# A graph network of four residual layers: the second convolution's product in three split float32r terms, the first norm's scale and shift on ScalarE, and another order on all engines

**Trace summary.** How to read it: one execution, slowest core, us unless ns; L and a number is a source line. 1 busy time by engine, 2 the same in 40 slices (tenths; PEclk the granted TensorE clock), 3 DMA queues, 4 the chain that set the end, 5 groups by cost and what they waited for, 6 DMA issues and landing times.

```text
span 673.8 us, 15026 instructions
## 1 busy us (share of the span) xinstructions
PE 640.9 (95%) x3420; PEld 518.0 (77%) x3420; DVE 592.5 (88%) x2485; ACT 461.3 (68%) x1492; POOL 293.5 (44%) x483
## 2 busy tenths in 40 slices
PE   5999999999999999999999999999999999999972
PEld 3778878878788877878888877877888788888751
DVE  4689999999999989999999999999999999998863
ACT  3356767767776767767776777777767777777753
POOL 2244434544444444544545444454544434453221
PEclk9999999999999999999999999999999999999995
DMA  8220301112030211202122120211213021200001
GB/s 296 83 95 2 85 28 48 63 48 95 1 107 36 80 64 47 95 1 80 64 57 85 45 98 1 80 63 49 95 29 114 1 79 64 80 1 32 1 1 63
DMA packets 18087, 41.44 MB, mean 61 GB/s; under 512 B 4304, under 2 KB 4816, under 8 KB 18000
## 3 DMA queue, kind: packets, MB, share of 16 engines
q1 hardware_dynamic: 18000, 40.48, 18.1%
HBM read 32.05 MB, written 8.42 MB: 60 GB/s over the span
## 4 chain that ended last, share of the span: by engine, by line
PE 87%; DVE 6%; issue 4%; POOL 1%; ACT 1%; DMA 1%; DVEq 0%; SPq 0%; POOLq 0%; ACTq 0%
PE bank_conv L442 17%; PE bank_l L442 16%; PE bank_sh L436 9%; PE bank_agg L436 8%; PE bank_l L413 6%; PE bank_l L431 4%; PE bank_l L436 4%; PE bank_conv L413 4%; PE bank_l L414 4%; PE bank_l L416 4%; PE bank_conv L416 4%; PE bank_conv L414 4%; PE bank_adj L406 2%; PE bank_adj L486 1%; DVE x L690 1%
## 5 line engine op out<-in xcount | busy, mean ns | idle before, releaser
L442 PE MATMUL bank_l<-wl,ax_t 128*128 128x256 f32 x512 | 130.7, 397 | 1.2 <-ACT ax_t L580 0.7
L442 PE MATMUL bank_conv<-w_centred,sh_t 128*128 128x256 f32 x512 | 125.7, 388 | 0.9 <-ACT sh_t L575 0.9
L1021 POOL TENSOR_TENSOR rstd_l<-var_eps_l,minus_half 128x1 f32<-128x1 f32 x192 | 108.7, 575 | 14.8 <-ACT squares_l L614 9.7
L442 PEld LDWEIGHTS bank_conv<-w_centred,sh_t 128*128 128x128 f32 x512 | 92.0, 189 | 24.1 <-ACT sh_t L575 14.2
L442 PEld LDWEIGHTS bank_l<-wl,ax_t 128*128 128x128 f32 x512 | 87.4, 190 | 23.4 <-ACT ax_t L580 15.4
L1046 POOL TENSOR_TENSOR xt_lo<-xt_in,xt_hi 128x256 fp32r<-128x256 f32 x64 | 47.9, 749 | 116.3 <-ACT xt_hi L551 116.3
L1014 POOL TENSOR_TENSOR var_eps_l<-mean_var_l,eps_col 128x1 f32<-128x1 f32 x64 | 19.2, 299 | 135.8 <-DVE mean_var_l L673 135.8
L575 ACT ACTIVATE sh_t<-bank_sh 128x512 f32<-128x512 f32 x64 | 38.2, 597 | 57.0 <-PE bank_sh L436 57.0
L436 PEld LDWEIGHTS bank_sh<-s_scaled,h 128*128 128x128 f32 x512 | 63.6, 191 | 14.6 <-DVE s_scaled L838 12.0
L1021 POOL TENSOR_TENSOR rstd_l1a<-var_eps_l1a,minus_half 128x1 f32<-128x1 f32 x64 | 42.1, 657 | 70.3 <-ACT squares_l1a L614 69.4
L436 PE MATMUL bank_sh<-s_scaled,h 128*128 128x128 f32 x512 | 70.5, 281 | 2.1 <-DVE w_centred L725 1.0
(11 more groups left out here) (109 smaller groups left out, 1681.0 us busy)
## 6 DMA issues: line engine op xcount, KB each, us to landing
x_in<-in_x_nodes SPq DMA_DIRECT2D x16, 512.0 KB, 4.3
out_x<-out_st SPq DMA_DIRECT2D x16, 512.0 KB, 4.8
xt_in<-in_x_feats SPq DMA_DIRECT2D x15, 512.0 KB, 3.3
a_in<-in_adj_rows SPq DMA_DIRECT2D x16, 256.0 KB, 2.7
at_in<-in_adj_cols SPq DMA_DIRECT2D x16, 256.0 KB, 2.9
deg_row<-degrees_dram SPq DMA_DIRECT2D x15, 256.0 KB, 3.9
w_raw<-in_w_t SPq DMA_DIRECT2D x2, 512.0 KB, 6.4
w_raw<-in_w_t SPq DMA_DIRECT2D x2, 256.0 KB, 3.3
```

Of the source, the lines that this page charges most:

```text
L442: mm = pe.matmul(psum[:, 0:F], chunk(stationary, c), w[:, c], start=(c == 0), stop=(c == n - 1))
L1021: pool.tensor_tensor(rstd[n][:, r:r + 1], var_eps[n][:, r:r + 1], minus_half[:], ALU.pow).then_inc(rstd_ready[n], 1)
```

**Starting point.**

| What | Before |
| --- | --- |
| time, median of 3 runs (range) | 678.36 us (677.0 to 679.38) |
| the profiled execution's own time / its span | 675.69 us / 673.8 us |
| TensorE busy, share | 640.9 us, 95% |
| VectorE busy, share | 592.5 us, 88% |
| ScalarE busy, share | 461.3 us, 68% |
| GpSimd busy, share | 293.5 us, 44% |
| mean granted TensorE clock | 0.986 of full speed |
| two steps' starts on TensorE (adjacency, 400.40 and 410.16) | 9.76 us apart |
| weight load, mean of one, of conv2's product | 189 ns |
| ScalarE norm of l3 (out_st) / its shift_std, mean of one | 610 ns / 294 ns |
| PE, waits on other engines of over 1 us | 6.8 on w_lo, 5.9 on att_t, 3.2 on wh, 1.5 on y, 1.4 on x, 1.0 on w_centred |

**Reference program.**

```python
x = _layernorm(x + _L0_gnn_ref(x, adj, L0_gnn_W), axis=-1)
x = _layernorm(x + _L1_gnn_ref(x, adj, W1, b1, gamma, beta, W2, b2), axis=-1)
x = _layernorm(x + _L2_gnn_ref(x, adj, L2_gnn_W, L2_gnn_b), axis=-1)
x = _layernorm(x + _L3_gnn_ref(x, adj, L3_gnn_W, L3_gnn_a), axis=-1)

def _L0_gnn_ref(x, adj, W):
    agg = adj @ x / max(sum(adj), 1e-6)
    return relu(concat([x, agg]) @ W.T)
def _L1_gnn_ref(x, adj, W1, b1, gamma, beta, W2, b2):
    h = relu(hypergraph_conv(x, adj, W1, b1))    # 256 -> 512 features
    h = layer_norm(h, gamma, beta)
    return hypergraph_conv(h, adj, W2, b2) + x   # 512 -> 256 features
def hypergraph_conv(x, adj, W, b):
    H = (adj != 0); w = adj[0]
    return 1/(H @ w) * (H @ (1/H.sum(0) * (H.T @ (x @ W.T)))) + b
def _L2_gnn_ref(x, adj, W, b):
    return adj @ (x @ W + b) / sum(adj)
def _L3_gnn_ref(x, adj, W, a):
    Wh = x @ W
    e = leaky_relu(Wh @ a[:256] + (Wh @ a[256:]).T, 0.2)
    attention = softmax(where(adj > 0.5, e, -9e15), axis=1)
    return elu(attention @ Wh)
```

**Modification.** The output of conv2's aggregation is rounded to float32r by ScalarE (`round_sh`), and VectorE subtracts that from the PSUM bank to get the rest (`split_sh`). The weights are split in the same way once. The product then takes twelve float32r matmuls per graph, in `split_product`, in place of four float32 ones. The norm of l0 moves from VectorE (`l0_norm` with `norm_apply`) to ScalarE (`shift_norm`, `scale_shift`). The stages of all four engines stand in another order and with other lags. Declarations and some bank conditions are left out here.

```diff
@@ -445,7 +452,7 @@
 
             def conv1_aggregate(g):
                 made(pe, normed["l0"], g)
-                bank_free(g, z_split, ax_kept, -2)
+                bank_free(g, z_split, ax_kept, -3)
                 made(pe, adj_kept, g)
                 aggregate(bank_agg, x1[:, g % 2], adj_sb[:, g % 8, 0:P], KT, sx_done)
 
...
@@ -460,24 +467,28 @@
 
             def conv2_aggregate(g):
                 made(pe, normed["l1a"], g)
-                freed(pe, sh_kept, g, 1)
+                freed(pe, sh_split, g, 1)
                 if g == 0:
                     pe.wait_ge(rows_kept, 1)
                 aggregate(bank_sh, h[:, g % 2], s_scaled[:, g % 2], HT, sh_done)
 
             def conv2_product(g):
-                made(pe, sh_kept, g)
+                r = g % 2
+                made(pe, sh_split, g)
                 freed(pe, y_ready["l1b"], g, 1)
-                product(bank_conv2, sh_t[:, g % 2], w2_centred, HT, conv2_done)
+                if g == 0:
+                    pe.wait_ge(w2_split, 1)
+                split_product(bank_conv2[:, 0:F], [chunk(sh_hi[:, r], c) for c in range(HT)],
+                              [chunk(sh_lo[:, r], c) for c in range(HT)], w2_hi, w2_lo, conv2_done)
 
             def l2_aggregate(g):
                 made(pe, normed["l1b"], g)
-                bank_free(g, ax_kept, z_split, 1)
+                bank_free(g, ax_kept, z_split, 2)
                 aggregate(bank_agg, x2[:, g % 2], an_t[:, g // GROUP % 2, g % GROUP], KT, ax_done)
 
             def l2_product(g):
                 made(pe, ax_kept, g)
-                bank_free(g, y_ready["l2"], ax3_kept, -1)
+                bank_free(g, y_ready["l2"], ax3_kept, -2)
                 product(bank_l2, ax_t[:, g % 2], wl2, KT, l2_done)
 
             def l3_sources(g):
...
@@ -497,23 +508,23 @@
                 product(bank_l3, ax3_t[:, g % 2], wl3, KT, l3_done)
 
             def step(s):
-                stage_begun(l0_project, s, 1)
-                stage(l3_aggregate, s, 5)
+                stage(adjacency, s, 1)
+                stage(l3_aggregate, s, 6)
+                stage(l0_aggregate, s, 1)
+                stage(l3_sources, s, 5)
+                stage(conv2_aggregate, s, 3)
                 stage(l2_aggregate, s, 4)
-                stage(adjacency, s, 0)
-                stage(l3_product, s, 5)
-                stage(l2_product, s, 4)
-                stage(conv2_aggregate, s, 3)
-                stage(conv1_aggregate, s, 2)
-                stage(l0_aggregate, s, 1)
-                stage(conv2_product, s, 3)
-                stage(l3_sources, s, 4)
                 stage(conv1_product, s, 2)
                 if s == 2:
                     constant_rows()
+                stage(l2_product, s, 4)
+                stage(l3_product, s, 6)
+                stage(conv2_product, s, 3)
+                stage_begun(l0_project, s, 0)
+                stage(conv1_aggregate, s, 1)
             l0_project(0)
             first_degree_rows()
-            run(step, 0, 5)
+            run(step, 0, 6)
 
 
         @block.scalar
...
@@ -569,10 +580,14 @@
                 act.activation(h[:, r], u[:, r], ACT.Relu, accum_out=y_sum["l1a"][:, r:r + 1])\
                     .then_inc(h_relu, 1)
 
-            def keep_sh(g):
+            def round_w2():
+                act.wait_ge(rows_kept, 1)
+                act.activation(w2_hi[:], w2_centred[:], ACT.Copy).then_inc(w2_rounded, 1)
+
+            def round_sh(g):
                 made(act, sh_done, g)
                 freed(act, conv2_done, g)
-                act.activation(sh_t[:, g % 2], bank_sh[:], ACT.Copy).then_inc(sh_kept, 1)
+                act.activation(sh_hi[:, g % 2], bank_sh[:], ACT.Copy).then_inc(sh_rounded, 1)
 
             def keep_ax(g):
                 made(act, ax_done, g)
...
@@ -615,47 +630,61 @@
                                bias=mean_shift[n][:, r, 1:2],
                                accum_out=var_eps[n][:, r:r + 1]).then_inc(var_eps_ready[n], 1)
 
-            def shift_l3(g):
-
-                r = g % 2
-                made(act, rstd_ready["l3"], g)
-                act.activation(shift_std[:, r:r + 1], mean_shift["l3"][:, r, 0:1], ACT.Copy,
-                               scale=rstd["l3"][:, r:r + 1]).then_inc(shift_std_ready, 1)
+            def shift_norm(g, n):
+
+                r = g % 2
+                made(act, rstd_ready[n], g)
+                act.activation(shift_std[n][:, r:r + 1], mean_shift[n][:, r, 0:1], ACT.Copy,
+                               scale=rstd[n][:, r:r + 1]).then_inc(shift_std_ready[n], 1)
+
+            def scale_shift(g, n, dst):
+                r = g % 2
+                act.activation(dst, Y[n][:, r], ACT.Identity, scale=rstd[n][:, r:r + 1],
+                               bias=shift_std[n][:, r:r + 1]).then_inc(normed[n], 1)
+
+            def l0_norm(g):
+                made(act, shift_std_ready["l0"], g)
+                freed(act, sx_done, g)
+                freed(act, base_ready, g)
+                scale_shift(g, "l0", x1[:, g % 2])
 
             def norm_l3(g):
-                r, i, j = g % 2, g // GROUP % 2, g % GROUP
-                made(act, shift_std_ready, g)
+                i, j = g // GROUP % 2, g % GROUP
+                made(act, shift_std_ready["l3"], g)
                 if j == 0:
                     act.wait_ge(stored[i], g // (2 * GROUP) * 16 + 16)
-                act.activation(out_st[:, i, j], y3[:, r], ACT.Identity, scale=rstd["l3"][:, r:r + 1],
-                               bias=shift_std[:, r:r + 1]).then_inc(normed["l3"], 1)
+                scale_shift(g, "l3", out_st[:, i, j])
 
             def step(s):
-                stage(keep_adj, s, 1)
-                stage(variance, s, 8, "l3")
-                stage(norm_l3, s, 9)
-                stage(keep_sh, s, 4)
+                stage(shift_norm, s, 3, "l0")
+                stage(l0_norm, s, 3)
+                stage(norm_l3, s, 10)
+                stage(relu_u, s, 4)
+                stage(exp_elu, s, 8)
+                stage(variance, s, 4, "l1a")
+                stage_group_begun(edge_weights, s, 1)
+                stage(variance, s, 5, "l1b")
+                stage(keep_pb, s, 2)
+                if s == 2:
+                    round_w1()
                 stage(round_z, s, 3)
-                stage(exp_elu, s, 6)
-                stage_group_begun(edge_weights, s, -1)
-                stage(shift_l3, s, 8)
-                stage(leaky, s, 5)
+                stage(keep_adj, s, 2)
+                stage(variance, s, 9, "l3")
+                stage(keep_ax3, s, 7)
+                stage(leaky, s, 6)
+                stage(variance, s, 2, "l0")
+                if s == 4:
+                    round_w2()
+                stage(round_sh, s, 4)
+                stage(keep_ax, s, 5)
+                stage(shift_norm, s, 9, "l3")
+                stage(exp_att, s, 6)
                 stage_begun(round_xt, s, 0)
-                stage(exp_att, s, 5)
-                stage(variance, s, 4, "l1b")
-                stage(variance, s, 2, "l0")
-                stage(relu_u, s, 3)
-                stage(keep_ax3, s, 5)
-                stage(variance, s, 3, "l1a")
-                stage(keep_ax, s, 4)
-                stage(keep_pb, s, 1)
-                if s == 1:
-                    round_w1()
             round_xt(0)
             for c in range(KT):
                 round_w0(c)
             edge_weights(0)
-            run(step, 1, 9)
+            run(step, 0, 10)
 
 
         @block.vector
...
@@ -680,7 +709,7 @@
                 w = WIDTH[n]
                 total = y_sum[n][:, r:r + 1]
                 if n != "l1a":
-                    dve.tensor_scalar(mean_shift[n][:, r, 0:1], total, (-1.0 if n == "l3" else 1.0) / w,
+                    dve.tensor_scalar(mean_shift[n][:, r, 0:1], total, (-1.0 if n in SCALED else 1.0) / w,
                                       None, ALU.mult)
                 dve.tensor_scalar(mean_shift[n][:, r, 1:2], total, -(w ** -1.5), (EPS_LN / w) ** 0.5,
                                   ALU.mult, ALU.add).then_inc(means_ready[n], 1)
...
@@ -714,6 +743,11 @@
                     ins = dve.tensor_scalar(w2_gamma[:, c], w2_raw[:, c], gamma_col[:, c:c + 1], None,
                                             ALU.mult)
                 ins.then_inc(w2_scaled, 1)
+
+            def split_w2():
+                dve.wait_ge(w2_rounded, 1)
+                dve.tensor_tensor(w2_lo[:], w2_centred[:], w2_hi[:].bitcast(F32), ALU.subtract)\
+                    .then_inc(w2_split, 1)
 
             def keep_rows():
 
...
@@ -807,13 +841,6 @@
                                          accum_out=y_sum["l0"][:, r:r + 1])\
                     .then_inc(y_ready["l0"], 1)
 
-            def l0_norm(g):
-                made(dve, rstd_ready["l0"], g)
-                freed(dve, sx_done, g)
-                freed(dve, base_ready, g)
-                norm_apply("l0", x1[:, g % 2], mean_shift["l0"][:, g % 2, 0:1], g)
-
-
```

(112 more changed lines are left out.)

**Effect.** Run time went down by 3.7%.

The kernel after took 652.88 us (median of 4 runs, 652.48 to 654.52) against 678.19 us (4 runs) before on the same chip: the ratio is 0.9631, 95% interval 0.9607 to 0.9655, or 25.3 us less. Its profiled execution spans 651.4 us; that of before spans 673.8 us.

What follows compares the result with a forecast made beforehand. The prediction took TensorE to bound the kernel, with VectorE the next limit. From 678.4 us it took 17.5 us for the split product and added 2 us for the ends: about 663 us, between 652 and 680.

Steps and rivals of the forecast that it cites:

- the sum: Whole kernel: 678.4 us before, 17.5 us less from the product, 2 us more at the ends, about 663 us.
- few new waits: New order of stages: 4 us and more between each product and the norm's consumer, so few new waits expected.
- the 9.76 us between two steps of TensorE: TensorE's loop: two steps start 9.76 us apart, with TensorE busy 95% of the span and bounding the kernel.
- The split product on TensorE: Second convolution's product: twelve float32r matmuls for eight recorded float32 ones, about 1.55 us against 1.80 us, 16 to 19 us less.
- VectorE "about even": VectorE per graph: gains a subtraction like the 734 ns of u, loses the 679 ns norm, about 9.3 us.
- takes back most: VectorE: if the norm's 679 ns holds a wait another instruction inherits, 9.55 us per graph, undoing most of the gain.
- The other side: Split product: twelve weight loads not hidden, 190 ns each, 2.28 us against 1.80 us, some 710 us; chance of slower 0.13.

**Why the prediction was right in size and wrong in its reason.**

The forecast was 663 us (652 to 680); the kernel takes 652.9 us. The range held, within 1 us of its edge, and that is luck: 28 us of gain that the sum did not have, from the order, came in place of 17.5 us of gain that it did have, from the product, which became a loss.

- **Main cause: the new order, not the product.** With the float32 product and the norm on VectorE as before, the new order alone takes 648.7 us against 676.9 us (ratio 0.9582, 0.9563 to 0.9601): 28 us of gain, where the whole change has 25. The forecast gave the order no share of the sum; it only expected of it "few new waits". That is the step that failed: it took the 9.76 us between two steps of TensorE for TensorE's own work. In the kernel before a step takes 9.89 us on average between 200 and 600 us; with the same matmuls in the new order it takes 9.44 us. In the old order TensorE's weight loads waited 41 us in 400 us for results that came just as they were needed (the copies of sh_t and ax_t, s_scaled, and y of l0, which frees the bank of l0's projection); in the new order they waited 11 us. These waits do not show in the busy time of the matmul row, 396.5 of 400 us in both, because a matmul's modelled record reaches over them. The Trainium skill, Perfetto Trace Analysis, section Identifying the Most-Contended Engine, says that the matmul row's busy share is not a good measure of how close the engine is to its limit, and names the weight loads' busy share as one to use instead. This case agrees: the matmul row was busy 95% of the span in both orders, the weight loads 77% in the old one and 82% in the new one.

- **The split product on TensorE: sized right, but without the effect.** Forecast were 0.25 to 0.3 us less per graph; the trace has 4.57 us against 4.85 us for the same stretch with and without the split, 0.28 us. Forecast from it were 16 to 19 us of gain. With only the float32 product put back the kernel took 644.8 us, 8 us less than with the split. The term of the sum was -17.5 us and is +8 us. With the norm left on VectorE the split costs 32.5 us (681.2 against 648.7 us).

- **VectorE "about even", at 9.3 us per graph: so it came out, but it was not the limit's price.** The forecast set the subtraction that makes sh_lo (685 ns in the trace) against the norm's 679 ns. VectorE's busy time did stay even, 595.7 us against 592.5 us, which is 9.3 us per graph. But records that follow closely overlap, and their lengths together grew by 25 us. The kernel's step is 9.53 us on average between 200 and 600 us, with VectorE busy for 96% of it, and at that step VectorE is the bound: with the norm put back on VectorE the kernel took 681.2 us, 28 us more; with four matmuls fewer per graph on TensorE, and VectorE's work kept, it took 651.6 us, 1.3 us less. The forecast also said that VectorE comes to 9.55 us and takes back most if the 679 ns hold a wait that another instruction inherits. They held one: alone the norm takes 0.41 us, but once in four graphs it took 1.50 us. The small `dn` went from 160 to 651 ns on average and `dn_rowsum` from 162 to 385 ns. It was not the norm's leaving that did this, though: with the new order alone and the norm still on VectorE, `dn` took 627 ns. Without the split the norm's move is worth only 4 us (648.7 to 644.8 us). "Takes back most" was meant as most of 17.5 us; in fact the split lost more on VectorE than it gave on TensorE, because in the new order TensorE and VectorE are so close that the added 685 ns make VectorE the slower one.

- **The other side** (weight loads at 190 ns each, 710 us) did not come: the twelve matmuls took 1.52 us, and after the first they started every 0.117 us.

Why the old order holds TensorE back could be followed only in part. With the waits of two products for fresh copies removed it took 673.6 us, with the wait for the norm's statistics removed 674.9 us, with both 670.2 us, against 677 us. In each of these runs l0's projection still started 0.15 us after VectorE had made y of l0, a path of 1.62 us in most steps from the transpose behind conv2's product, where TensorE has 1.56 us of work. When that result too was made early, together with the rounding of xt, the attention scores wh came late instead, and the kernel took 695.8 us. That several such short distances together cost most of the 28 us is argued from the traces; no run of the old order came near 649 us. By an estimate from the traces, TensorE's own list could account for 0.2 us of the 0.45 us per step; that stays open.

**What to carry to other kernels.**

In a pipeline over several in-order engines, do not take the distance between two steps of the busiest engine for its work: look at the weight loads' waits, and at how long before its use each result comes. Such waits are a sign and not a price: here 17.9 us of them in 400 us could be removed for a gain of 3.7 us in 677. If several results come just in time, removing one wait moves little, and an order with more distance can be worth more than a faster instruction: here 28 us against a loss of 8. When the two busiest engines are within a few per cent, a change that takes time from one and gives it to the other should be tried with each half alone: here the order and the norm's move without the split made the better kernel, 644.8 against 652.9 us.

**What the runs showed of the hardware.**

- **VectorE and GpSimd hold each other up, and the victim changes with the order.** Before, the first norm took 1.50 us instead of 0.41 us once in four graphs, while GpSimd made an_t in 1.68 us:

```profile
399.85 1.50 DVE L690 TENSOR_SCALAR x<-y,mean_shift_l,rstd_l 128x256 f32<-128x256 f32 x1
```

```profile
399.52 1.68 POOL L1032 TENSOR_TENSOR an_t<-at_in,deg_row 128x512 f32<-128x512 f32 x1
```

  After, an_t falls on `dn`, and xt_lo behind it on `dn_rowsum`. VectorE's and GpSimd's timelines of the kernel after:

```profile
422.37 1.28 DVE L826 SCALAR_TENSOR_TENSOR dn<-adj_sb,dn_rec 128x2 f32<-128x2 f32 x1
423.75 0.58 DVE L829 TENSOR_TENSOR dn_rowsum<-dn,adj_sb 128x2 f32<-128x2 f32 x1
```

```profile
422.09 1.54 POOL L1068 TENSOR_TENSOR an_t<-at_in,deg_row 128x512 f32<-128x512 f32 x1
423.60 0.73 POOL L1082 TENSOR_TENSOR xt_lo<-xt_in,xt_hi 128x256 fp32r<-128x256 f32 x1
```

  `dn` ends when an_t ends, at 423.6, and `dn_rowsum` when xt_lo ends, at 424.3. The Trainium skill, SBUF — State Buffer, section Who interferes with whom, says that a VectorE instruction with two SBUF inputs contends with a GpSimd instruction that reads SBUF. The traces agree: dn and dn_rowsum read two SBUF tiles each, and the 0.42 us product for wh, which reads two as well, took 0.83 us beside xt_lo.

- **Float32r at 256 columns runs at the full rate of the 512-column ones.** In the kernel after, starts are 0.117 us apart for 256 columns and 0.23 us for 512, each with its own weight load recorded at 188 ns, so loads of 188 ns can follow every 0.117 us. From the page of the kernel after:

```profile
L420 PEld LDWEIGHTS bank_conv<-w_hi,sh_hi 128*128 128x128 f32 x256 | 48.1, 188 | 17.9 <-DVE sh_lo L872 16.7
```

  A float32 matmul of 256 columns leaves two records 0.216 us apart (1.73 us for eight when nothing is waited for), so three float32r products of 256 columns take 0.35 us in place of 0.43 us. Where a float32 product is followed by a float32r one, the float32r one starts about 0.2 us sooner and its own stretch is as much longer (1.54 and 1.58 us, against 1.73 and 1.39 us), so neither should be measured alone.
